# Routing with fewer steps, and the second attention's prologue and steady step in another order

## The edit

In the second attention, the statistics, the shift, the scale and the rounding of x become separate functions that are called among the projections and scores; the prologue of all engines has a new order, and the last conversion of the rounded x to bf16 moves from ScalarE to VectorE. The scales and rounding of x's groups 2 and 3 move into steps 0, 2, 4 and 6. In each step VectorE quantises the sums of b and scales q of b+4 ahead of the first masks of b+3, and finishes the output of b ahead of the second masks; TensorE takes the second scores of b+3 behind the output projection.

In the routing, the product with the block number moves from GpSimd to ScalarE, as K passes with a constant scale; the table of each run's expert comes from a matmul; the closing arithmetic has fewer steps; the weights are loaded ahead of the store of the normed rows; and every second filler matmul of the scoring loop goes.

```diff
 # second attention, GpSimd
-            layernorm_gpsimd(nc, pool, veps, rstd, minus_half, s_const, s_veps, s_rstd)
...
+            inverse_deviation(0)
...
             for u in range(U):
                 spread(Batch(0, u))
+                if u == 0:
+                    inverse_deviation(2)
+                    inverse_deviation(3)
 # ScalarE
-            for b in (b0, b1, b2, b3):
-                evacuate_inputs(b)
-                if b.u > 0:
-                    round_x(b.u)
-                evacuate_q(b)
-                if b is b2:
-                    for c in range(4):
-                        exponents(b0, c)
-            for c in range(4):
-                evacuate_e(b0, c)
-                exponents(b1, c)
+            normalise(0)
+            normalise(1)
+            evacuate_inputs(b0)
+            evacuate_q(b0)
+            evacuate_inputs(b1)
+            normalise(2)
+            normalise(3)
+            exponents(b0, 0)
+            evacuate_q(b1)
+            exponents(b0, 1)
+            evacuate_inputs(b2)
+            exponents(b0, 2)
+            exponents(b0, 3)
+            exponents(b1, 0)
+            evacuate_q(b2)
...
-                    if c == 1 and more[4]:
+                    if c == 0 and more[4]:
                         evacuate_inputs(b.ahead(4))
 # VectorE
-            for b, scored_b in ((b0, None), (b1, b0), (b2, b1), (b3, b2)):
-                scale_q(b)
-                bias_kv(b)
-                if b.u + 1 < NB // GROUP:
-                    quantise_x(b.u + 1)
-                if scored_b:
-                    score(scored_b, range(4))
+            statistics(0)
+            statistics(1)
+            shift_of(0)
+            dve.wait_ge(padded, 3)
+            bias_kv(b0)
+            shift_of(1)
+            scale_of_x(0)
+            round_x(0)
+            statistics(2)
+            scale_q(b0)
+            shift_of(2)
+            statistics(3)
+            score(b0, (0, 1))
+            shift_of(3)
+            bias_kv(b1)
+            score(b0, (2, 3))
+            scale_q(b1)
+            score(b1, (0, 1))
+            bias_kv(b2)
+            score(b1, (2, 3))
+            scale_q(b2)
+            scale_of_x(1)
+            round_x(1)
+            score(b2, (0, 1))
+            bias_kv(b3)
+            score(b2, (2, 3))
+            scale_q(b3)
             collect(b0)
 
             def step(b):
                 n1, n3, n4 = (b.ahead(k) for k in (1, 3, 4))
-                if not n3.known_past(NB):
-                    score(n3, (0, 1))
                 quantise(b)
                 if not n4.known_past(NB):
                     scale_q(n4)
+                if not n3.known_past(NB):
+                    score(n3, (0, 1))
+                if not n4.known_past(NB):
                     bias_kv(n4)
+                finish(b)
                 if not n3.known_past(NB):
                     score(n3, (2, 3))
-                finish(b)
                 if not n1.known_past(NB):
                     collect(n1)
+                if b.j in (0, 4):
+                    scale_of_x(b.j // GROUP + 2)
+                if b.j in (2, 6):
+                    round_x(b.j // GROUP + 2)
 # TensorE, step
                 if not n4.known_past(NB):
                     transpose_inputs(n4)
+                transpose_o(b)
                 if not n3.known_past(NB):
                     scores(n3, 0)
-                transpose_o(b)
                 if not n4.known_past(NB):
                     project_q(n4)
                     project_kv(n4)
-                if not n3.known_past(NB):
-                    scores(n3, 1)
                 transpose_qo(b)
                 if not n4.known_past(NB):
                     transpose_q(n4)
+
+                def between():
+                    project_out(b)
+                    if not n3.known_past(NB):
+                        scores(n3, 1)
+
                 if not n1.known_past(NB):
-                    weigh(n1, lambda: project_out(b))
+                    weigh(n1, between)
 # routing
-                nc.gpsimd.tensor_tensor(is_tile[:, b % MB, 2], is_tile[:, b % MB, 0],
-                                        block_nos[:, b, :].unsqueeze(2).broadcast_to([P, K, NT]), ALU.mult).then_inc(blocks_marked, 1)
...
+                nc.scalar.activation(is_tile[:, b % MB, 1], is_tile[:, b % MB, 0], ACT.Copy, scale=number[:, 0:1])
+                for k in range(K):
+                    last = nc.scalar.activation(is_tile[:, b % MB, 2, k], is_tile[:, b % MB, 0, k], ACT.Copy,
+                                                scale=float(P * b + TOKENS * k))
+                last.then_inc(tokens_marked, 1)
...
-                stay_awake(1)
+                if b % 2 == 0:
+                    stay_awake(1)
```

More of the change, by code:

```diff
@@ L882, in _, with inverse_deviation @@
         def _(pool):
-            layernorm_gpsimd(nc, pool, veps, rstd, minus_half, s_const, s_veps, s_rstd)
+            def inverse_deviation(g):
+                b = slice(g * GROUP, (g + 1) * GROUP)
+                pool.wait_ge(s_veps, g + 1)
+                nc.gpsimd.tensor_tensor(rstd[:, b], veps[:, b], minus_half[:, b], ALU.pow).then_inc(s_rstd, 1)
+            nc.gpsimd.memset(minus_half[:], -0.5).then_inc(s_const, 1)
             nc.gpsimd.memset(headmask[:], 1.0).then_inc(padded, 1)
+            pool.wait_ge(s_const, 1)
+            inverse_deviation(0)
             nc.gpsimd.memset(vpad[:].rearrange("p u h d -> p (u h d)"), 0.0).then_inc(padded, 1)
@@ L892, in _ @@
                                     pattern=[[HD1, 8]], channel_multiplier=-1).then_inc(padded2, 1)
+            inverse_deviation(1)
             pool.wait_ge(padded2, 1)
@@ L928, in _, with normalise @@
         def _(act):
[L930 to L940, removed]
+            def normalise(g):
+                act.wait_ge(s_shift, g + 1)
+                for b in range(g * GROUP, (g + 1) * GROUP):
+                    nc.scalar.activation(xn[:, b, :], keep.x[:, b, :], ACT.Identity, bias=shift[:, b:b + 1],
+                                         scale=rstd[:, b:b + 1]).then_inc(s_xn, 1)
             def evacuate_inputs(b):
@@ L978, in _ @@
             b0, b1, b2, b3 = (Batch(0, u) for u in range(U))
-            for b in (b0, b1, b2, b3):
-                evacuate_inputs(b)
-                if b.u > 0:
-                    round_x(b.u)
-                evacuate_q(b)
-                if b is b2:
-                    for c in range(4):
-                        exponents(b0, c)
-            for c in range(4):
-                evacuate_e(b0, c)
-                exponents(b1, c)
+            normalise(0)
[13 more added lines that the diff above has]
+            evacuate_q(b2)
+            exponents(b1, 1)
+            evacuate_e(b0, 0)
+            exponents(b1, 2)
+            evacuate_inputs(b3)
+            evacuate_e(b0, 1)
+            exponents(b1, 3)
+            evacuate_e(b0, 2)
+            evacuate_e(b0, 3)
+            evacuate_q(b3)
             def step(b):
@@ L1008, in _, with statistics, shift_of, scale_of_x @@
         def _(dve):
-            def shift_group(group):
+            def statistics(g):
+                group = range(g * GROUP, (g + 1) * GROUP)
+                for b in group:
+                    last = nc.vector.bn_stats(stats[:, b, :], keep.x[:, b, :])
+                last.then_inc(s_stats, 1)
+                dve.wait_ge(s_stats, g + 1)
+                for b in group:
+                    last = nc.vector.bn_aggr(mv[:, b, :], stats[:, b, :])
+                last.then_inc(s_mv, 1)
+                dve.wait_ge(s_mv, g + 1)
                 b = slice(group[0], group[-1] + 1)
+                nc.vector.tensor_scalar(veps[:, b], mv[:, b, 1], LN_EPS, None, ALU.add).then_inc(s_veps, 1)
+            def shift_of(g):
+                b = slice(g * GROUP, (g + 1) * GROUP)
+                dve.wait_ge(s_rstd, g + 1)
                 nc.vector.scalar_tensor_tensor(shift[:, b], mv[:, b, 0], -1.0, rstd[:, b], ALU.mult, ALU.mult).then_inc(s_shift, 1)
-            layernorm_vector(nc, dve, keep.x, stats, mv, veps, rstd, xn, s_stats, s_mv, s_veps, s_rstd, s_xn,
-                             other_finish=shift_group)
-            def quantise_x(g):
+            def scale_of_x(g):
                 b = slice(g * GROUP, (g + 1) * GROUP)
@@ L1024, in quantise_x, with round_x @@
                 nc.vector.reciprocal(rsx[:, b], sx[:, b]).then_inc(x_step, 1)
+            def round_x(g):
+                b = slice(g * GROUP, (g + 1) * GROUP)
                 dve.wait_ge(x_step, 5 * g + 3)
@@ L1029, in quantise_x @@
                 dve.wait_ge(x_step, 5 * g + 4)
-                nc.vector.tensor_scalar(xn[:, b], xn[:, b], ROUND + 127.0, ROUND - 127.0, ALU.min, ALU.max).then_inc(x_step, 1)
-            quantise_x(0)
-            dve.wait_ge(padded, 3)
+                nc.vector.tensor_scalar(xn[:, b], xn[:, b], ROUND, 127.0, ALU.subtract, ALU.min).then_inc(x_step, 1)
+                dve.wait_ge(x_step, 5 * g + 5)
```

(93 more changed lines are left out.)

## The program it belongs to

```python
x = x + tanh(g_xattn[0]) * xattn0(layernorm(x), ctx, ...)
x = x + tanh(g_ffn[0])   * ffn0(layernorm(x), ...)        # top 2 of 16 experts
x = x + tanh(g_xattn[1]) * xattn1(layernorm(x), ctx, ...)
x = x + tanh(g_ffn[1])   * ffn1(layernorm(x), ...)        # top 4 of 16 experts

def dyn_quant(x):                       # by row
    s = max(max(abs(x)) / 127, 1e-8); return clip(round(x / s), -127, 127), s
def xattn1(x, cond, mask):              # 16 heads of 16
    q = w8a8(x, wq, bq); k = cond @ wk.T + bk; v = cond @ wv.T + bv
    o = softmax(q k^T / 4 + mask) v
    return w8a8(o, wo, bo)              # o is quantised by row, too
def ffn1(x):
    top_val, top_idx = top_k(x @ router.T + router_bias, 4)
    ...                                 # every token's chosen experts, weighted and summed
```

## Where the time went without the edit

| what | value |
|---|---|
| median of three runs | 1068.78 us (1068.18 to 1074.34) |
| the profiled execution's own time | 1073.67 us |
| its span in the trace | 1071.7 us |
| TensorE, matmuls | 787.2 us busy, 73% |
| VectorE | 757.5 us, 71% |
| ScalarE | 568.1 us, 53% |
| GpSimd | 466.2 us, 43% |

### One profiled run, no edit

One profiled execution on the slowest core, in us unless ns is written; L12 is line 12 of the kernel. 1 busy time (PEld: TensorE's weight loads), 2 busy tenths in 40 slices (PEclk: granted clock), 3 DMA queues, 4 the chain that ended last, 5 costly groups with the idle time before them and its releaser, 6 DMA issues. The chain is left out here.

```text
span 1071.7 us, 21346 instructions
## 1 busy us (share of the span) xinstructions
PE 787.2 (73%) x6394; PEld 506.9 (47%) x6395; DVE 757.5 (71%) x2468; ACT 568.1 (53%) x1479; POOL 466.2 (43%) x575
## 2 busy tenths in 40 slices
PE   2598888888872698861658888747349999999950
PEld 1233333333351343330336555436148999999940
DVE  7988887878159322248648777746967888888868
ACT  2046666667722444444268989932235655666522
POOL 5724443341022556644203332321345666667634
PEclk9569999999985768885779999968569999999985
DMA  7857775662034222234000000006912222222339
GB/s 253 176 119 157 147 136 110 132 131 44 3 119 138 74 83 88 86 118 130 8 15 17 24 18 15 2 2 236 393 40 75 88 93 88 92 85 93 93 121 309
DMA packets 106265, 111.18 MB, mean 104 GB/s; under 512 B 10448, under 2 KB 97376, under 8 KB 105440
## 3 DMA queue, kind: packets, MB, share of 16 engines
q1 hardware_dynamic: 91056, 76.46, 26.3%
q0 software_dynamic: 11520, 31.47, 9.5%
q10 hardware_dynamic: 3616, 2.36, 0.9%
HBM read 75.07 MB, written 35.19 MB: 103 GB/s over the span
## 5 line engine op out<-in xcount | busy, mean ns | idle before, releaser
L496 ACT ACTIVATE a_E<-a_psB 128x512 f32<-128x512 f32 x256 | 145.6, 597 | 85.1 <-PE a_psB L686 69.1
L551 DVE TENSOR_REDUCE a_nm<-a_psA 128x2 f32<-128x512 f32 x256 | 165.7, 687 | 31.8 <-PE a_psA L656 31.0
L1928 PE MATMUL L_t_psG<-L_t_xT,L_t_wtile 128*128 128x128 f32 x1280 | 159.1, 278 | 1.7 <-ACT L_t_xT L1692 1.7
L1928 PEld LDWEIGHTS L_t_psG<-L_t_xT,L_t_wtile 128*128 128x128 f32 x1280 | 153.7, 193 | 12.5 <-issue 10.4
L1662 POOL DMA_INDIRECT L_results<-L_t_y,L_target x120 | 119.2, 993 | 73.3 <-DVE L_t_y L1845 51.6
L1656 POOL DMA_INDIRECT L_t_x<-L_normed,L_source x120 | 116.6, 972 | 69.6 <-PE L_t_psX L1914 46.0
L686 PE MATMUL a_psB<-a_qstk,a_kstk 60*128 60x256 bf16 x512 | 93.5, 280 | 20.8 <-ACT a_E L496 19.6
L656 PE MATMUL a_psA<-a_kstk,a_qstk 60*128 60x256 bf16 x512 | 100.7, 297 | 2.8 <-DMA a_kstk<-a_stack 2.7
L962 ACT ACTIVATE a_E<-a_S,a_nmax 128x128 f32<-128x128 f32 x256 | 98.8, 389 | 1.3
L1719 ACT ACTIVATE L_t_wtile<-L_wup 128x1024 f32 x80 | 83.5, 1045 | 21.5 <-issue 12.6
L702 PE MATMUL a_psND<-a_E,a_vpad 128*32 128x256 f32 x1024 | 82.9, 396 | 10.0 <-issue 9.2
(11 more groups left out here) (255 smaller groups left out, 1802.7 us busy)
## 6 DMA issues: line engine op xcount, KB each, us to landing
L_t_rows<-L_results SPq DMA_DIRECT2D x24, 512.0 KB, 4.6
a_stack<-a_hi SPq DMA_DIRECT2D x32, 192.0 KB, 2.6
a_qstk<-a_stack SPq DMA_DIRECT2D x32, 192.0 KB
a_kstk<-a_stack SPq DMA_DIRECT2D x32, 192.0 KB
a_stack<-a_mid SPq DMA_DIRECT2D x32, 128.0 KB, 2.5
L_normed<-L_r_xn SPq DMA_DIRECT2D x2, 2048.0 KB, 8.6
L_wdown<-in_L_down SPq DMA_DIRECT2D x1, 4096.0 KB, 34.9
L_wup<-in_L_up SPq DMA_DIRECT2D x1, 3072.0 KB, 17.7
```

Of the source, the lines that this page charges most:

```text
L496: nc.scalar.activation(E[:, c % 8], psB[c % 2][:], ACT.Exp, scale=SCALE0).then_inc(b_exp, 1)
L551: nc.vector.tensor_reduce(nm[:, v, tt, 4 * k + e:4 * k + e + 3:2], score_bank(b, c)[:], AX.X, ALU.max, negate=True).then_inc(a_max, 1)
L1928: last = nc.tensor.matmul(psG[b.u][:, f * P:f * P + P], wtile[:, b.u % 2, k, f * P:f * P + P], xT[:, b.u % 2, k, :], start=(k == 0), stop= ...
```

## A guess before measuring

No engine was taken as full: in the second attention ScalarE and VectorE alternate in waiting for each other through TensorE. Terms 14 - 5 + 8 + 7 = 24 us off 1068.78 gave 1045 us, between 1030 and 1061.

## Measured

New time over old: 0.9745, so faster.

The changed kernel takes 1046.86 us (median of four runs, 1041.76 to 1048.87), the kernel before, over four runs now, 1071.56 us. The ratio is 0.9745, with a 95% interval of 0.9703 to 0.9786: about 25 us faster. The profiled execution of the changed kernel took 1041.76 us, its span is 1040.0 us.

What follows compares the result with a forecast made beforehand.

Steps and rivals of the forecast that it cites:

- The prologue, forecast at 14 us: Second attention's start: one further group quantised ahead, projections no longer queued behind it; steady loop starts about 14 us earlier.
- The scaling and rounding moved into four steps, charged at 5 us: Second attention's steps: two groups of x, some 2 us of VectorE per step, partly hidden; charged 5 us.
- The gain in the steady step: Second attention: ScalarE's waits for quantised sums (0.44 us) and q (0.33 us) nearly vanish; 0.7 us in 12 steps, 8 us.
- the way to a slower kernel: Steady step: masks' second half waits for output projection, behind ScalarE's exponents; 12 us steps lose 20 us, time 1073 us.
- The routings, forecast at 7 us: Both routings: fewer closing steps and half the filler matmuls, perhaps 3 us each; 7 us with the first routing's loop.

## Afterwards

### Why the prediction was right in the total and wrong in one of its steps

The forecast was 1045 us, the change took 1046.86 us against 1071.56 us before. The main cause is the second attention's prologue: in the traces it is 14.5 us shorter, from 62.9 to 48.4 us between the first statistics and the steady loop's first exponents. In five traces with the new prologue it took 47.3 to 51.2 us, in two with the old one 62.9 and 64.4. The two routings give 9.6 us more (6.4 and 3.2 us), the attention's tail 1.3, and the 13 steady steps take 2.2 us back. The times of the parts do not confirm this ranking: the attention alone made the kernel 5 to 18 us faster, the routings alone 12 to 20 us, more than their stretches show.

- **The prologue, forecast at 14 us: 14.5 us.** It has two halves. With the third and fourth group of x scaled and rounded in the prologue again, the loop started 6.9 us later; so 6.9 us come from putting that work off, and the other 7.6 us, by difference, from the new order of statistics, projections and scores. The forecast laid the gain on both, without a split. It also read a row wrongly: it took the exponents at 557.23 us for the loop's first, but they were the last quarter of block 1, and the loop's own began at 558.76 us.
- **The scaling and rounding moved into four steps, charged at 5 us: 1.4 us.** The steady steps took 137.0 us with that work and 135.6 us with it left in the prologue. With the step's old order it lengthened the four steps by 4.0 us, near the charge; the new order hides most of that. This was not foreseen.
- **The gain in the steady step, the removal of two of ScalarE's waits, did not come: "With the sums quantised first, both waits should nearly vanish: about 0.7 us in each of 12 steps, 8 us."** Both waits vanished, but the step went from 10.37 to 10.40 us. The new order puts the output's finish ahead of the second masks, and TensorE's second scores behind the output projection, and the next exponents wait for those masks. So ScalarE, which waited 0.77 us in the middle of a step, waits 1.29 us near its end. With the step's old order put back, steps and tail took 163.7 us against 161.9: the new order as a whole is worth less than 2 us. With the second scores put ahead of the output projection alone, a plain step took 9.74 us: this shows that the chain closes the step. The forecast named that chain, but only as the way to a slower kernel, with steps of 12 us where it gave 10.40; it should have gone into the sum, as the end of the wait that replaces the one removed.
- **The routings, forecast at 7 us: 9.6 us.** In the second routing the loop that makes the one-hot marks gained little, 1.8 us, as forecast: with two buffers VectorE waits 5.6 us for TensorE to return them. The first routing's loop gained 1.9 us. The table of each run's expert had cost VectorE two passes of 1.47 us on one partition behind the marks:

```profile
782.49 1.47 DVE L1563 TENSOR_TENSOR L_r_past<-L_r_run_no,L_r_sums 1x1280 f32<-1x1280 f32 x1
783.99 1.47 DVE L1565 TENSOR_REDUCE L_r_run_sum<-L_r_past 1x80 f32<-1x1280 f32 x1
```

  Without them and with the shorter closing arithmetic the stretch from the last mark to the sources fell from 5.4 to 2.2 us and from 5.8 to 3.4 us; the table's new steps ahead of the marks take 0.5 us of it back in each routing. In the first routing the way to the logits, with half the filler matmuls, fell from 21.6 to 19.8 us; with all of them back it was 21.6 us again. In the second nothing was gained: 21.4 us before, 21.8 us after.

That the total came out is in part luck, as the errors cancel. The steps, moved work included, were forecast 3 us shorter and came out 2.2 us longer, 5.2 us missed; the prologue gave 0.5 us more than forecast, the routings 2.6, and the tail, which had no term, 1.3: 23.2 us in place of 24.

Open is how far the routings also help the tiles behind them. With the routings alone changed the kernel was 12 to 20 us faster, more than the 9.1 us that they gained in its trace, which is that of its longest execution (1079.81 us). The first experts' tiles took 137.7 to 146.3 us in six traces with the new routings, at a granted clock of 0.81 to 0.92, and 145.6 and 145.8 us in two with the old ones, at 0.79. The filler matmuls do not force the lower clock: with all of them back the tiles ran at 0.92, in one trace. Whether the new routings make the higher clock likelier or it came by chance was not settled; in the profiled execution of the changed kernel it is worth 7.9 us in the trace, and that execution was 5.1 us below the median.

### What to carry to other kernels

When a wait is removed from a step, follow the engine that waited to its next wait, and read there what ends it: a reordering is worth only the distance to that second chain, and here that was nothing. Work put off into steps in which an engine has slack can be nearly free (1.4 us for 8 us of VectorE's work), but the same slack can't be spent twice: when a further reordering had brought plain steps to 9.74 us, the steps behind that work still took up to 11.7 us. In a prologue, count the time from first input to first use on the engine that bounds the loop; 14.5 us came from there, by order and by work put off.

### What the runs showed of the hardware

- In the second routing of the kernel before, GpSimd's product with the block number and one of VectorE's one-hot marks began at the same moment, 775.55 us, and the mark ended just behind the product. VectorE's timeline, then GpSimd's:

```profile
775.24 0.23 DVE L1559 TENSOR_SCALAR L_r_is_tile<-L_r_tile_nos,L_r_in_tile 128x80 bf16<-128x80 bf16 x1
...
775.55 0.76 DVE L1559 TENSOR_SCALAR L_r_is_tile<-L_r_tile_nos,L_r_in_tile 128x80 bf16<-128x80 bf16 x1
```

```profile
775.55 0.72 POOL L1424 TENSOR_TENSOR L_r_is_tile<-L_r_is_tile,L_r_block_nos 128x320 bf16<-128x320 bf16 x1 [1.06 <-DVE L_r_is_tile L1559]
```

  13 of the 64 marks went so, at 0.75 to 0.76 us; the others took 0.23 to 0.24 us, as all 64 do after the change. The Trainium skill, "SBUF — State Buffer", section "SBUF: two separate sides", says that GpSimd and a VectorE instruction in a two-port mode share a pair of ports, which the one that starts first holds for its whole instruction. The trace agrees in its times, 0.76 us for the mark beside 0.72 us for the product; the ports themselves it does not show.
- Narrow passes on ScalarE are cheap: in the changed routing four of 128x80 took 0.73 us together, 252 ns each, and replace a GpSimd pass of 718 ns. The Trainium skill, "ScalarE: Activation LUTs", section "What ACT_TABLE_LOAD costs", gives 186 ns + 0.833 ns per column for a pass with constant scale and bias, and an overlap of about 93 ns from one to the next. An estimate from these figures is 253 ns for a pass and 0.73 us for four; the trace agrees.
- TensorE's granted clock fell to its lower level (1.2 GHz) among dense tiles of the first experts: in the kernel before it was 1.00 from 374.0 to 384.3 us, with TensorE busy 7.95 of 10.3 us and no pause longer than 1.13 us, and 0.50 from there to 404.8 us, with TensorE busy 20.45 of 20.5 us. In the changed kernel it stayed at 0.88 and more in each 10 us between 380 and 440 us, in the same tile code.
